# Routed down projection in three passes from weights split per tile; query and key bias written into the bank

**Trace summary.** How to read it: one execution, slowest core, us unless ns; L and a number is a source line. 1 busy time by engine, 2 the same in 40 slices (tenths; PEclk the granted TensorE clock), 3 DMA queues, 4 the chain that set the end, 5 groups by cost and what they waited for, 6 DMA issues and landing times.

```text
span 867.0 us, 20739 instructions
## 1 busy us (share of the span) xinstructions
PE 814.6 (94%) x6414; PEld 669.0 (77%) x6415; DVE 463.7 (53%) x1369; ACT 395.7 (46%) x909; POOL 396.3 (46%) x566
## 2 busy tenths in 40 slices
PE   3899999999999889999979999999999999999981
PEld 3687777777787678888768888888888888888871
DVE  4778888888888659665422233222233222233265
ACT  4456566656665444543323333333333333333344
POOL 4555566756575102887703433333433333333305
PEclk9999999999999999999989999999999999999996
DMA  3454322121201124754512333323233332333365
GB/s 122 143 206 179 124 69 62 50 80 57 62 26 51 38 74 134 216 187 153 175 44 49 49 50 55 55 49 49 49 50 56 53 49 49 49 50 54 61 201 194
DMA packets 54174, 76.36 MB, mean 88 GB/s; under 512 B 6752, under 2 KB 47328, under 8 KB 52960
## 3 DMA queue, kind: packets, MB, share of 16 engines
q1 hardware_dynamic: 34624, 44.83, 15.9%
q0 software_dynamic: 13296, 17.87, 12.2%
q10 hardware_dynamic: 6192, 12.85, 5.0%
HBM read 38.87 MB, written 36.66 MB: 87 GB/s over the span
## 4 chain that ended last, share of the span: by engine, by line
PE 78%; POOL 9%; DVE 5%; issue 4%; ACT 3%; DMA 2%; SPq 0%; POOLq 0%; ACTq 0%; DVEq 0%
PE psum L769 26%; PE psum L858 16%; PE psum L631 8%; POOL slot_rows L564 8%; PE psum L836 4%; PE psum L685 4%; PE psum L668 4%; PE psum L726 3%; PE psum L690 2%; PE psum L751 2%; PE psum L697 2%; PE psum L739 2%; PE psum L655 2%; PE psum L628 1%; PE psum L717 1%
## 5 line engine op out<-in xcount | busy, mean ns | idle before, releaser
L1311 DVE TENSOR_TENSOR h_sb<-psum,h_sb 128x512 f32<-128x512 f32 x103 | 71.1, 691 | 194.3 <-PE psum L769 187.9
L858 PE MATMUL psum<-down_sb,hT_sb 128*128 x568 | 134.4, 379 | 0.0
L595 POOL DMA_INDIRECT sum_rows<-y_sb,back_index x71 | 111.8, 1575 | 33.3 <-issue 33.3
L858 PEld LDWEIGHTS psum<-down_sb,hT_sb 128*128 128x128 f32 x568 | 102.3, 190 | 11.0
L556 POOL TENSOR_TENSOR turn<-ones 128x1 f32<-128x1 f32 x87 | 17.2, 198 | 197.5 <-ACT y_sb L1115 190.7
L998 ACT ACTIVATE h_sb<-psum 128x512 f32<-128x512 f32 x103 | 61.6, 599 | 88.1 <-PE psum L769 81.9
L992 ACT ACTIVATE in_hi<-psum 128x256 fp32r<-128x256 f32 x103 | 39.6, 384 | 108.6 <-PE psum L751 108.6
L769 PE MATMUL psum<-up_all,in_hi 128*128 x284 | 87.6, 390 | 0.0
L1221 DVE TENSOR_TENSOR scores<-psum,causal 128x1024 f32<-128x1024 f32 x64 | 78.0, 1220 | 10.1 <-PE psum L668 10.0
L1115 ACT ACTIVATE y_sb<-psum,slot_weight 128x256 f32<-128x256 f32 x71 | 33.7, 475 | 99.3 <-PE psum L858 99.3
L494 POOL TENSOR_TENSOR q_pair<-kerT,head_of_pair 128x256 f32<-128x256 f32 x64 | 42.7, 686 | 61.8 <-ACT kerT L943 61.8
(11 more groups left out here) (194 smaller groups left out, 1963.0 us busy)
## 6 DMA issues: line engine op xcount, KB each, us to landing
slot_rows<-zero_rows SPq DMA_DIRECT2D x8, 1174.5 KB, 5.1
in_sb<-slot_rows SPq DMA_DIRECT2D x71, 130.5 KB, 2.5
xT_sb<-xT SPq DMA_DIRECT2D x32, 128.0 KB, 3.3
x_sb<-x SPq DMA_DIRECT2D x32, 128.0 KB, 2.0
down_sb<-ffn_w SPq DMA_DIRECT2D x8, 512.0 KB, 3.9
gate_raw<-ffn_w ACTq DMA_DIRECT2D x8, 512.0 KB, 4.1
up_raw<-ffn_w ACTq DMA_DIRECT2D x8, 512.0 KB, 4.2
own_sb<-sum_rows SPq DMA_DIRECT2D x16, 256.0 KB, 5.1
```

What stands on the lines that cost most here:

```text
L595: pool.indirect_dma_start(out=sum_rows, in_=y_sb[:, b, :], in_offset=None, out_offset=bass.IndirectOffsetOnAxis(ap=back_index[:, m % 4:m % ...
L858: mm = pe.matmul(y_ps(i, t.parity == 0), h_part[:, m, :], w, start=m == 0 and n == 0, stop=m == inner - 1 and n == len(parts) - 1)
L1311: dve.tensor_tensor(h_sb[:, :], up_ps, h_sb[:, :], ALU.mult).then_inc(h_done, 1)
```

**Starting point.**

| What | Value |
|---|---|
| Time, median of 3 runs | 871.21 us (869.56 to 872.18) |
| Profiled execution: time, span | 868.77 us, 867.0 us |
| Busy TensorE, VectorE, ScalarE, GpSimd | 94%, 53%, 46%, 46% |
| Mean granted clock of TensorE | 0.981 |
| Chain that ended last: TensorE share | 78% |
| of it gate and up (L769), down (L858), bias matmul (L628) | 26%, 16%, 1% |
| Three-pass down product of one shared tile, first start to last end | 393.21 to 394.83 us |
| Step of one shared tile, gate matmul to next gate matmul | 390.25 to 395.02 us |

**Task.**

```python
qkv = x @ Wqkv + bqkv
q, k, v = jnp.split(qkv, 3, axis=2)
kerq, kerk = square(gamma * normalised(q or k) + beta)
out = causal linear attention of kerq, kerk, v
x = _layernorm(x + out @ Wo + bo)

shared = silu(xt @ sg_w.T) * (xt @ su_w.T) @ sd_w.T
g = jnp.einsum('th,eih->tei', xt, wg)
u = jnp.einsum('th,eih->tei', xt, wu)
h = jax.nn.silu(g) * u
y = jnp.einsum('tei,ehi->teh', h, wd)
routed = jnp.einsum('te,teh->th', w, y)      # w: the two best experts of a row
x = _layernorm(xt + shared + routed)
```

**Modification.** The down weights of a routed tile's expert are split per tile: ScalarE copies the high part into `down_hi`, VectorE subtracts it into `down_lo`, and the down product is three fp32r passes as for shared tiles. `hT_lo` is now made for routed tiles too. The shared expert's down weights are loaded a second time and split again after the last routed tile. On ScalarE, `copy_y` moves behind `copy_h`. In the attention stage ScalarE copies the bias into the bank (`put_bias`), and from tile 2 on the product of queries and keys accumulates on it without the bias matmul.

```diff
 # TensorE
-                wait(pe, norm_done, i * 2)
+                if bias_by_matmul:          # i < 2
+                    wait(pe, norm_done, i * 2)
+                else:
+                    pe.wait_ge(bias_put, i - 1)
...
-            def down(t, e, own=None):
+            def down(t, routed):
                 i = t.index
-                if own is None:
-                    pe.wait_ge(hT_done, i + 1)
-                else:
-                    pe.wait_ge(hT_lo_done, i + 1 - own)
+                pe.wait_ge(hT_lo_done, i + 1)
+                if routed:
+                    pe.wait_ge(part_lo_done, i - early + 1)
+                elif i >= routed_end:
+                    pe.wait_ge(part_lo_done, slot_tiles + 1)
...
-                    if own is None:
-                        parts = ((hT_sb, down_sb[:, bass.ds(e, 1), words].rearrange("p e n -> p (e n)")),)
-                    else:
-                        parts = ((hT_hi, down_hi[:, words]), (hT_hi, down_lo[:, words]), (hT_lo, down_hi[:, words]))
+                parts = ((hT_hi, down_hi), (hT_hi, down_lo), (hT_lo, down_hi))
 # ScalarE
+            def put_bias(t):
+                act.wait_ge(norm_done, t.index * 2)
+                act.activation(qk_ps, bqkv_sb[:, 0:2 * C], ACT.Copy).then_inc(bias_put, 1)
...
+            def split_down_hi(t):
+                m = t.index - early
...
+                    e = act.value_load(expert_i[0:1, bass.ds(m, 1)], min_val=0, max_val=E - 1)
+                    words_of_expert = down_sb[:, bass.ds(e, 1), :].rearrange("p e n -> p (e n)")
+                act.wait_ge(y_mm, t.index)
+                act.activation(down_hi[:, :], words_of_expert, ACT.Copy).then_inc(part_hi_done, 1)
...
-            def ffn_step(now, after=None, last=None, routed=False, routed_now=False):
+            def ffn_step(now, after=None, last=None, split=False):
                 silu(now)
                 if after:
                     copy_in(after)
-                if last and routed:
+                if split:
+                    split_down_hi(now)
+                copy_h(now)
+                if last:
                     copy_y(last)
-                copy_h(now, routed_now)
 # VectorE
+            def split_down_lo(t):
+                m = t.index - early
...
+                    e = dve.value_load(expert_i[0:1, bass.ds(m, 1)], min_val=0, max_val=E - 1)
+                    words_of_expert = down_sb[:, bass.ds(e, 1), :].rearrange("p e n -> p (e n)")
+                dve.wait_ge(part_hi_done, m + 1)
+                dve.tensor_tensor(down_lo[:, :], words_of_expert, down_hi[:, :].bitcast(F32),
+                                  ALU.subtract).then_inc(part_lo_done, 1)
...
-            def routed_step(now, after=None):
+            def routed_step(now, after):
                 hidden(now)
-                if after:
-                    low_in(after)
-                    weigh_slots(after)
+                low_in(after)
+                weigh_slots(after)
+                split_down_lo(now)
+                low_h(now)
 # SyncE
+                if n == early + 3:
+                    sp.wait_ge(y_done, early)
+                    sp.dma_start(shared_down, ffn_w[E, :, GU:]).then_inc(shared_down_loaded, 16)
```

More of the change, by code:

```diff
@@ L126, in post_ln_block @@
         h_sb = sb("h_sb", [I])
-        with ExitStack() as place:
-            hT_sb = sb("hT_sb", [inner, P], stack=place)
         hT_hi = sb("hT_hi", [inner, P], F32R)
@@ L197, in post_ln_block @@
         with ExitStack() as place:
-            sb("all_but_last", [4 * E * CHUNK - 6 * C * halves], stack=place)
+            sb("all_but_last", [4 * E * CHUNK - 9 * C], stack=place)
             wqkv_sb = sb("wqkv_sb", [halves, 3 * C], stack=place)
             bqkv_sb = sb("bqkv_sb", [3 * C], stack=place)
-        assert (tiles - SIDE) * ROW <= 8 * CHUNK
+        assert (tiles - SIDE) * ROW <= 8 * CHUNK - 3 * C
         used = [0]
@@ L252, in raw_words @@
             return gate_raw[:, e, :] if which == GATE else up_raw[:, e, LOW, :]
+        shared_down = flat(x1_side[:, :, :])[:, 0:DN]
         def x1_row(t):
@@ L262, in post_ln_block @@
         names = """down_hi_done down_lo_done hT_lo_done w_hi_done w_lo_done x_hi_done x_lo_done consts_set masks_set tables_set wqkv_loaded bqkv_loaded params_loaded gu_loaded zero_set zero_filled down_loaded hi_done lo_done
-            bias_zeroed bias_hi_done bias_lo_done bv_spread bv_mm bv_eps_set bo_ready qk_mm v_mm v_copied stats_done aggr_done std_done std_eps_done inv_std_done shift_done norm_done
+            bias_zeroed bias_hi_done bias_lo_done bias_put bv_spread bv_mm bv_eps_set bo_ready qk_mm v_mm v_copied stats_done aggr_done std_done std_eps_done inv_std_done shift_done norm_done
             qkT_mm ker_done qexp_done scan_done prod_done affine_done ktok_done score_mm mask_done group_mm num_copied
@@ L266, in post_ln_block @@
             ln_std_done ln_inv_done ln_shift_done x1_done x1T_mm x1T_done logit_done
-            eps_set sums_zeroed probs_done route member_done rank_mm total_mm position_done experts_done
+            eps_set sums_zeroed probs_done part_hi_done part_lo_done route member_done rank_mm total_mm position_done experts_done
             rows_numbered words_set turn_done choice_done part_done weight_done back_turn_done back_set y_turn_done inT_mm in_hi_done in_lo_done gu_mm silu_done h_done hT_mm hT_done y_mm y_done
@@ L272, in post_ln_block @@
          masks_set, tables_set, wqkv_loaded, bqkv_loaded, params_loaded, gu_loaded, zero_set, zero_filled,
[L273 to L282, removed]
+         down_loaded, hi_done, lo_done, bias_zeroed, bias_hi_done, bias_lo_done, bias_put, bv_spread, bv_mm,
+         bv_eps_set, bo_ready, qk_mm, v_mm, v_copied, stats_done, aggr_done, std_done, std_eps_done,
+         inv_std_done, shift_done, norm_done, qkT_mm, ker_done, qexp_done, scan_done, prod_done, affine_done,
+         ktok_done, score_mm, mask_done, group_mm, num_copied, den_done, inv_den_done, inv_spread, invT_mm,
+         attn_done, state_ready, wo_mm, xb_done, res_done, ln_stats_done, ln_aggr_done, ln_std_done,
+         ln_inv_done, ln_shift_done, x1_done, x1T_mm, x1T_done, logit_done, eps_set, sums_zeroed, probs_done,
+         part_hi_done, part_lo_done, route, member_done, rank_mm, total_mm, position_done, experts_done,
+         rows_numbered, words_set, turn_done, choice_done, part_done, weight_done, back_turn_done, back_set,
+         y_turn_done, inT_mm, in_hi_done, in_lo_done, gu_mm, silu_done, h_done, hT_mm, hT_done, y_mm, y_done,
+         f_stats_done, f_aggr_done, f_std_done, f_inv_done, f_shift_done, out_done, out_done_pool) = s.values()
         xT_loaded = [sem(f"xT_loaded{b}") for b in range(2)]
@@ L292, in post_ln_block @@
         late_stored = sem("late_stored")
+        shared_down_loaded = sem("shared_down_loaded")
         sums_started = sem("sums_started")
@@ L622, in _, with products_of_x @@
         def _(pe):
-            def products_of_x(dst, t, words, bias):
+            def products_of_x(dst, t, words, bias, put=False):
                 b = t.parity
@@ L630, in products_of_x @@
                     for n, (x_part, w) in enumerate(parts):
-                        mm = pe.matmul(dst, x_part[:, b, a, :], w[:, a, words], start=not bias and a == 0 and n == 0,
-                                       stop=a == halves - 1 and n == len(parts) - 1)
+                        mm = pe.matmul(dst, x_part[:, b, a, :], w[:, a, words], start=not bias and not put and a == 0 and n == 0,
+                                       stop=a == halves - 1 and n == len(parts) - 1, skip_group_check=put)
                 return mm
@@ L636, in qk @@
                 i = t.index
-                wait(pe, norm_done, i * 2)
+                bias_by_matmul = isinstance(i, int) and i < 2
+                if bias_by_matmul:
+                    wait(pe, norm_done, i * 2)
+                else:
+                    pe.wait_ge(bias_put, i - 1)
                 pe.wait_ge(x_lo_done, i + 1)
-                products_of_x(qk_ps, t, slice(0, 2 * C), True).then_inc(qk_mm, 1)
+                products_of_x(qk_ps, t, slice(0, 2 * C), bias_by_matmul, not bias_by_matmul).then_inc(qk_mm, 1)
             def values(t):
@@ L825, in _, with turn_h @@
             logit(last).then_inc(group_mm, 1)
-            def turn_h(t, own_last=None):
+            def turn_h(t):
                 i = t.index
                 pe.wait_ge(h_done, i + 1)
-                if own_last is None:
-                    wait(pe, hT_done, i)
-                else:
-                    pe.wait_ge(hT_lo_done, i - own_last)
+                wait(pe, hT_lo_done, i)
                 for m in range(inner):
@@ L850, in down, with ffn_step @@
                     pe.wait_ge(y_done, i - 3)
+                parts = ((hT_hi, down_hi), (hT_hi, down_lo), (hT_lo, down_hi))
                 for m in range(inner):
-                    words = slice(m * C, (m + 1) * C)
-                    if own is None:
```

(64 more changed lines are left out.)

**Predicted.** TensorE was taken to bound the routed stage at about 5.2 us per tile; a chain of about 6.1 us adds 0.9 us over 70 rounds, about +62 us, attention some -4 us: 929 us, 900 to 962 in 8 of 10 cases.

**Effect.** Change in run time: +11.7%.

| What | Before | After |
|---|---|---|
| Time, median | 870.38 us | 972.74 us |
| Ratio, 95% interval | | 1.1174 (1.1140 to 1.1207) |
| Profiled execution: time, span | 868.77, 867.0 us | 973.49, 971.7 us |
| Busy TensorE, VectorE, ScalarE, GpSimd | 94%, 53%, 46%, 46% | 83%, 61%, 49%, 41% |
| Mean granted clock of TensorE | 0.981 | 0.979 |

The change makes the kernel 102 us slower. The spans differ by 104.7 us, and the copies of y divide that: 11.3 us before the first one, 95.6 us between the first and the last, and 2.2 us less behind the last. The granted clock is the same, so the clock is no cause.

What follows compares the result with a forecast made beforehand.

Steps and rivals of the forecast that it cites:

- The chain: Routed stage: the round from one down product through splits and copies to the next takes about 6.1 us per tile.
- the seven terms: Routed round: high split 1.05, hidden rows 0.59, copy of y 0.47, weight 0.22, low split 1.22, low hidden rows 0.69, product 1.62 us.
- the hand-overs: Routed round: some 0.2 us, besides about 0.1 us between the copy of y and the weight.
- register loads of the expert's number on VectorE: Routed stage: named as something that could add to the +62 us; no size given.
- forecast +62 us of the routed stage: Routed stage: over 70 rounds, 0.9 us more than 5.2 us each, about +62 us.
- The bias part: Attention stage: 30 bias matmuls of about 0.2 us leave TensorE against a ScalarE copy of about 0.6 us per step: some -4 us.
- The three-pass product: Routed down product on TensorE: 1.62 us instead of 1.89; up to 0.4 us per tile could be had.
- The other side: Routed stage: low split not behind copy of y, step near 4.77 us, kernel about 838 us; chance of faster 0.06.
- The clock: TensorE: a lower granted clock from its new pauses could add to the +62 us; no size given.

**Why the prediction was right in kind and wrong in size.**

The prediction said 929 us (900 to 962); the kernel takes 972.74 us, ratio 1.1174 (1.1140 to 1.1207). It had the mechanism and the sign. Of the 44 us that it fell short, 34 are in the routed stage and 10 in the attention stage.

**Main cause.** The change puts VectorE's low split of the down weights behind `weigh_slots`, which waits for ScalarE's copy of y, which the change puts behind the high split and the copy of the hidden rows. With one buffer of split weights this whole chain starts only when the last down product ends (ScalarE sat 191.1 us ahead of high splits for it), and TensorE waits for the chain's end: 101.7 us of idle ahead of down products, where the kernel before had none for routed tiles. A routed tile takes 6.58 us instead of 5.21. With the slot weights alone put behind the low split and the low hidden rows, all work kept, the kernel took 884.03 us, 89 of the 102 us less.

**The chain, forecast at 6.1 us a tile.** Right in its links: high split, hidden rows, copy of y, weight, low split, low hidden rows, product came in that order, each within 0.05 us of its forecast (1.06, 0.58, 0.47, 0.22, 1.23, 0.68 and about 1.67 us). The terms of the sum as written make 6.16 us; it was carried on as 6.1. The measured tile took 6.58 us. With VectorE's load of the expert's number taken out of the chain it took 5.92 us, so the seven terms and the hand-overs were right to 0.2 us.

**The step that failed: the sum left out the register load.** The prediction named "register loads of the expert's number on VectorE" only as something that could add, and put them at nothing. VectorE loads the number for the low split behind the weight, and the weight waits for the copy of y. The load and its address work so filled a gap of 0.62 us per tile in which VectorE did nothing else. With the load alone put ahead of that wait the kernel took 926.74 us, 46 us less, or 0.66 us a tile. That is more than the 34 us between the forecast +62 us of the routed stage and the measured +95.6 us; the rest of the sum was too long by the difference, about 12 us (6.1 against 5.92 us a tile).

**The bias part, forecast at -4 us: wrong in sign.** Here the bias matmul gives way to a copy by ScalarE. Put alone on the kernel before, this cost 6 us (877.02 against 870.91, ratio 1.0071, 1.0054 to 1.0088). The prediction weighed the missing matmuls against a possible delay and let the matmuls win. But the copy of 0.60 us stands ahead of the inverses on ScalarE, which had 0.67 us of slack in a step that was looked at; TensorE then waited for them 24 times, 10.0 us in a stretch of 220 us where it had waited for nothing.

**The three-pass product, forecast to shorten TensorE's part by up to 0.4 us a tile: not had as a gain.** The product is shorter as said: from its first start to the turns behind it 1.73 us (602.75 to 604.48) before and 1.52 us now (659.91 to 661.43). The Trainium skill, "FP8 and Floating Point Precision", section "TensorE Precision Notes", says that true fp32 takes four passes; an estimate from it, four passes against three, would be a ratio of 1.33, and these rows show about 1.14. But with the slot weights put behind the low hidden rows the tile still took 5.30 us, not the shared step's 4.77. Part of that went with TensorE's own load of the expert's number: 16.4 us of idle before gate products from 480 to 830 us. With that load left out as well, all routed tiles taking expert 0's gate and up weights, the tile took 5.03 us and the kernel 865.01 us. The last 0.26 us above a shared step were not isolated; the timeline points to the round of split weights, in which each link starts within 0.22 us of the end of the one before.

**The other side, forecast at about 838 us if the low split did not stand behind the copy of y.** The kernel with the slot weights behind the low hidden rows meets this condition and took 884.03 us, still slower than before (ratio 1.0148, 1.0116 to 1.0181): the bias part cost 6 us instead of bringing 4, and the routed tile came down to 5.30 us and not to 4.77, in part for TensorE's load.

**The clock**, named as a risk, stayed the same: 0.979 against 0.981 in the mean, and 1.00 from 480 to 900 us in spite of the pauses.

**What to carry to other kernels.**

An operation put into an engine's list inherits every wait ahead of it: before adding a producer for the bounding engine, walk that engine's list and ask what the last wait in front of the new instruction is for. A single-buffered operand made per tile closes a loop through its consumer, so sum the loop itself, with copies and register loads. A register load belongs ahead of the waiting instruction, where the engine idles anyway: here that was worth 46 us.

**What the runs showed of the hardware that was not expected.**

A load of one number from on-chip memory into a register took 0.28 us on ScalarE's queue and 0.31 us on VectorE's (medians of 71), plus 0.15 to 0.19 us of address work behind it. On these two engines it kept its place behind an instruction that waited: 0.62 us of idle per tile on VectorE, and 0.25 us on ScalarE once the copy of y stood ahead of it.

TensorE's load of the number had cost almost nothing in the kernel before (0.2 us of idle before gate products from 480 to 810 us). With the slot weights put behind the low hidden rows, 15.6 us of idle stood there in 32 waits, and it went when the load was left out. Why it came into the open there is not shown. The shorter product alone does not explain it, since the changed kernel has that product too and no such idle.
